# Shared-expert tiles read saved transposed halves instead of transposing again

### What is the reference?

```python
x = x + tanh(g_xattn) * xattn(layernorm(x), ctx, ctx, mask, bias)
xf = layernorm(x).reshape(-1, 256)                 # 4096 tokens
shared = sum(ffn(xf, sw1[i], sw2[i], sw3[i]) for i in range(2))
rw, sel = top_k(xf @ router_w.T + expert_bias, 2)
rw = softmax(rw)
combine = einsum('tk,tke->te', rw, one_hot(sel, 8))
out = sum over e of combine[:, e] * ffn(xf, w1[e], w2[e], w3[e])
x = x + tanh(g_ffn) * (out + shared)
# ffn(x, w1, w2, w3) = (silu(x @ w1.T) * (x @ w3.T)) @ w2.T
```

### Which lines change?

1. The order of the shared tiles becomes pairs 14, 15, 1, 3, 5, 7, 9, 11, 13. Pairs 14 and 15 are used straight from the high and low parts that the router has left in SBUF.
2. For the odd pairs 1 to 13 those parts are written to DRAM (`xparts`, two stores of 128 KB each) by the sync engine once split, and a shared tile of such a pair takes them back by two plain loads, into the buffers of parts, once the tile two before has finished its first products. `transpose_rows`, `split_high` and `split_low` are gone, and so are the row loads for shared tiles.
3. The last unit of the filled pairs' second product moves behind the first shared unit's first products.
4. The 7 tiles of 128 get places of their own: three buffers of 256 columns, two such tiles in each, in turn. The parts of the first two are loaded during expert tiles 4 to 11, one transposing DMA per tile; the other five wait for the expert tiles 30 and 31 and the first tile of 128. Their token places come in one load.

```diff
-PRE = (1, 3, 5, 7, 9, 11, 13, 14, 15)
+PRE = (14, 15, 1, 3, 5, 7, 9, 11, 13)
...
+        half_places = carve([HALF_TILES, 4], F32, 4)
...
+        xparts = nc.dram_tensor("xparts", (NPAIR // 2 - 1, 2, P, C * W), F16).ap()
...
+        def half_part(parts, h):
+            part = parts[(0, 0, 2, 2, 1, 1, 0)[h]]
+            return part[:, :, bass.ts(h % 2, P)]
...
+            def save_parts(n):
+                sp.wait_ge(rl_ready, n + 1)
+                sp.dma_start(xparts[n // 2, 0], flat(xh[2])).then_inc(parts_saved, 16)
+                sp.dma_start(xparts[n // 2, 1], flat(xl[2])).then_inc(parts_saved, 16)
...
                 if i >= NROW:
                     save_rows(i - NROW)
+                    if (i - NROW) % 2:
+                        save_parts(i - NROW)
...
-            def load_shared(r, pair):
-                if r < 2:
-                    sp.wait_ge(rt_mm, NPAIR - 1 + r)
-                else:
-                    sp.wait_ge(tr_mm, r - 1)
-                sp.dma_start(rows[r % 2][:, :, 0:D], xrows[pair]).then_inc(rows_in[r % 2], 16)
+            def load_shared(r):
+                p = r % 2
+                sp.wait_ge(h3_mm, last_unit(r - 2) + 1)
+                sp.dma_start(flat(xh[1 + p]), xparts[PRE[r] // 2, 0]).then_inc(shared_in[p], 16)
+                sp.dma_start(flat(xl[1 + p]), xparts[PRE[r] // 2, 1]).then_inc(shared_in[p], 16)
...
             save_rows(13)
-            sp.wait_ge(rows_saved[1], 16 * 7)
+            save_parts(13)
             save_rows(14)
-            sp.wait_ge(rows_saved[0], 16 * 8)
-            load_shared(0, PRE[0])
             save_rows(15)
...
+            def load_half(h, only=None):
+                at = FULL_TILES * W + h * P
+                if h in (2, 3):
+                    sp.wait_ge(h3_mm, last_unit(RH - 2) + 1)
+                elif h in (4, 5):
+                    sp.wait_ge(h3_mm, last_unit(RH - 1) + 1)
+                elif h == 6:
+                    sp.wait_ge(h3_mm, last_unit(RH) + 1)
+                for part, place in enumerate((xh, xl)):
+                    for c in range(C):
+                        if only is None or only == C * part + c:
+                            col = part * D + c * P
+                            sp.dma_start(half_part(place, h)[:, c, :], xslots16[at:at + P, col:col + P],
+                                         transpose=True).then_inc(half_parts_in[h], 16)
...
+            sp.dma_start(half_places, xsh.rearrange("t p d -> p t d")[:, :, D:RW]).then_inc(half_places_in, 16)
             load_rows(1)
             store_shared(8)
-            for t in range(2, SLOT_TILES):
+            for t in range(2, FULL_TILES):
                 load_rows(t)
+                if 4 <= t < 12:
+                    load_half((t - 4) // 4, t % 4)
+            for h in range(2, HALF_TILES):
+                load_half(h)
...
@@ rows_high (ScalarE)
                 elif n % 2 and n >= 3:
                     act.wait_ge(router_mm, n - 1)
+                    act.wait_ge(parts_saved, 32 * (n // 2))
...
@@ body (TensorE)
-                        if sect == "1":
-                            pe.wait_ge(tl_ready, r + 1)
+                        if sect == "1" and r < 2:
+                            pe.wait_ge(rl_ready, PRE[r] + 1)
+                        elif sect == "1":
+                            pe.wait_ge(shared_in[p], 32 * (r // 2))
+                        elif sect == "E":
+                            pe.wait_ge(parts_in[p], 64 * k + 64)
                         else:
-                            pe.wait_ge(parts_in[p], 64 * k + 64)
+                            pe.wait_ge(half_parts_in[r - RH], 64)
...
-                    if last and nxt == "1":
-                        transpose_rows(r + 1, 1 - p, (r + 1) // 2)
...
                     up(u, j % 2, p, own if sect == "E" else j // 2 * shared2, j % 2)
+                    if known(u) and u == 0:
+                        fill_down_of(8 * FILL - 1)
```

More of the change, by code:

```diff
@@ L305, in build @@
         route_const = sem("route_const")
[L306 to L309, removed]
+        shared_in = [sem("shared_in0"), sem("shared_in1")]
+        parts_saved = sem("parts_saved")
         route = sem("route")
@@ L319, in build @@
         places_in = [sem("places_in0"), sem("places_in1")]
+        half_parts_in = [sem(f"half_parts_in{h}") for h in range(HALF_TILES)]
+        half_places_in = sem("half_places_in")
         scattered = [sem(f"scattered{n}") for n in range(3)]
@@ L613, in _ @@
             load_chunk(SHARED_CHUNKS + 2)
+            sp.wait_ge(rows_saved[0], 16 * 8)
             sp.wait_ge(rows_saved[1], 16 * 8)
-            load_shared(1, PRE[1])
             for n in range(3):
                 load_srow(n)
-            load_shared(2, PRE[2])
+            sp.wait_ge(parts_saved, 32 * (NPAIR // 2 - 1))
+            load_shared(2)
             def store_pair(n):
@@ L632, in _ @@
                     r = 3 + SHARED_AFTER.index(w)
-                    load_shared(r, PRE[r])
+                    load_shared(r)
                 if m == 9:
@@ L643, in load_rows @@
                 r, p = t + RE, (t + RE) % 2
-                n, at = (W, t * W) if t < FULL_TILES else (P, FULL_TILES * W + (t - FULL_TILES) * P)
                 sp.wait_ge(h3_mm, last_unit(r - 2) + 1)
@@ L648, in load_rows @@
                         col = part * D + c * P
-                        sp.dma_start(place[1 + p][:, c, 0:n], xslots16[at:at + n, col:col + P],
+                        sp.dma_start(place[1 + p][:, c, :], xslots16[t * W:(t + 1) * W, col:col + P],
                                      transpose=True).then_inc(parts_in[p], 16)
@@ L652, in load_rows @@
                     sp.wait_ge(tile_meta, 3 * t - 3)
[L653 to L656, removed]
+                sp.dma_start(tile_places[p], xsv[t][:, :, D:RW]).then_inc(places_in[p], 16)
+            def load_half(h, only=None):
[12 more added lines that the diff above has]
+                                         transpose=True).then_inc(half_parts_in[h], 16)
             for n in range(3):
@@ L1081, in _ @@
             high_at = [SHARED_CHUNKS]
[L1083 to L1089, removed]
             def send_high(n):
@@ L1099, in send_high @@
                 A.activation(send16[n % 3][:, :, 0:D], srow[n % 3], ACT.Copy).then_inc(send_hi, 1)
-            split_high(0, 0)
             act.wait_ge(route, EXP_STEP)
@@ L1123, in body @@
                 for u, j, last in steps(r, sect):
-                    if last and nxt == "1":
-                        split_high(r + 1, 1 - p)
                     act.wait_ge(h1_mm, u + 1)
@@ L1522, in _ @@
             fill_down_of(u + 6)
[L1524 to L1539, removed]
             def ranks():
@@ L1580, in up_half @@
                         hi, lo = wparts[:, bass.ds(at + col, HID)], wparts[:, bass.ds(at + (col + CHUNK), HID)]
-                        mm(o, xh[1 + p][:, c, 0:P], hi, start=(c == 0), stop=False)
-                        mm(o, xl[1 + p][:, c, 0:P], hi, start=False, stop=False)
-                        last = mm(o, xh[1 + p][:, c, 0:P], lo, start=False, stop=(c == C - 1))
+                        mm(o, half_part(xh, u - UH)[:, c, :], hi, start=(c == 0), stop=False)
+                        mm(o, half_part(xl, u - UH)[:, c, :], hi, start=False, stop=False)
+                        last = mm(o, half_part(xh, u - UH)[:, c, :], lo, start=False, stop=(c == C - 1))
                     last.then_inc(done, 1)
@@ L2038, in best_expert @@
                 link(V.tensor_tensor(hot, ie, over_e(sel), ALU.is_equal))
[L2040 to L2044, removed]
             best_expert(0, lg)
@@ L2149, in tile_tokens @@
             def tile_tokens(t, p, turn):
-                dve.wait_ge(places_in[p], 16 * turn + 16)
-                n = 1 if known(t) and t >= FULL_TILES else 2
-                place = tile_places[p][:, 0:n, :]
+                if known(t) and t >= FULL_TILES:
+                    dve.wait_ge(half_places_in, 16)
+                    n, place = 1, half_places[:, t - FULL_TILES:t - FULL_TILES + 1, :]
+                else:
+                    dve.wait_ge(places_in[p], 16 * turn + 16)
+                    n, place = 2, tile_places[p]
                 V.tensor_copy(tile_id[:, bass.ds(t, 1), 0:n].rearrange("p a w -> p (a w)"), place[:, :, 0]).then_inc(tile_meta, 1)
@@ L2179, in body @@
                 for u, j, last in steps(r, sect):
-                    if last and nxt == "1":
-                        split_low(r + 1, 1 - p)
                     hidden(u, j % 2)
```

### What does the profiler show before the change?

The page is one execution under the profiler, slowest core; times in us unless marked ns, Lnnn a source line. Parts: engine busy times, 40 slices in busy tenths (PEclk is TensorE's granted clock), DMA queues, the critical chain, the costliest instruction groups (busy, mean ns, idle before and its releaser), DMA issues.

```text
span 885.1 us, 23749 instructions
## 1 busy us (share of the span) xinstructions
PE 802.6 (91%) x8741; PEld 692.6 (78%) x8742; DVE 539.3 (61%) x1202; ACT 458.7 (52%) x865; POOL 422.9 (48%) x441
## 2 busy tenths in 40 slices
PE   6787888999999999998999989999999999999773
PEld 4566677888888888887888878888888888888542
DVE  6687867878777787766886657644343343443321
ACT  5678978788888888763334333322222222222231
POOL 7356555556565665551068757013443334433322
PEclk9999999999999999999999999999999999999997
DMA  7754453344444442023067867435544554444432
GB/s 218 191 130 124 88 142 93 104 98 111 110 110 110 110 108 64 15 74 119 2 202 258 275 191 255 125 62 70 69 63 64 71 72 68 65 63 69 56 42 24
DMA packets 113478, 94.80 MB, mean 107 GB/s; under 512 B 59088, under 2 KB 103856, under 8 KB 113392
## 3 DMA queue, kind: packets, MB, share of 16 engines
q1 hardware_dynamic: 95680, 62.74, 29.8%
q0 software_dynamic: 16096, 28.75, 15.2%
q10 hardware_dynamic: 1616, 2.13, 0.7%
HBM read 34.24 MB, written 37.13 MB: 81 GB/s over the span
## 4 chain that ended last, share of the span: by engine, by line
PE 67%; DVE 12%; DMA 5%; ACT 5%; issue 5%; SPq 4%; POOL 0%; ACTq 0%; DVEq 0%; POOLq 0%
PE bank L1565 9%; PE bank L1566 9%; PE bank L1567 9%; PE bank L1614 4%; PE bank L1172 4%; PE bank L1616 4%; PE bank L1617 4%; SPq L649 3%; DMA arena<-xrows 3%; DVE arena L1753 2%; PE bank L1224 2%; PE bank L1364 2%; PE bank L1366 2%; PE bank L1365 2%; PE bank L1249 2%
## 5 line engine op out<-in xcount | busy, mean ns | idle before, releaser
L1565 PE MATMUL bank<-arena 128*128 128x256 f16 x800 | 218.9, 274 | 0.0
L1566 PE MATMUL bank<-arena 128*128 128x256 f16 x800 | 218.9, 274 | 0.0
L1567 PE MATMUL bank<-arena 128*128 128x256 f16 x800 | 218.8, 273 | 0.0
L816 POOL DMA_INDIRECT out<-arena x71 | 111.1, 1565 | 216.2 <-ACT arena L1113 199.0
L2059 DVE TENSOR_TENSOR arena<-arena,bank 128x512 f32<-128x512 f32 x107 | 73.6, 688 | 204.3 <-PE bank L1567 183.0
L693 POOL TENSOR_TENSOR arena<-arena 128x512 f16<-128x512 f32 x128 | 135.5, 1060 | 101.6 <-ACT arena L921 100.9
L1131 ACT ACTIVATE arena<-bank 128x512 f32<-128x512 f32 x107 | 63.8, 597 | 202.0 <-PE bank L1567 184.0
L1753 DVE TENSOR_REDUCE arena<-bank 128x4 f32<-128x512 f32 x128 | 87.7, 687 | 58.8 <-PE bank L1224 58.1
L1614 PE MATMUL bank<-arena 128*128 (+1 forms) x400 | 109.1, 273 | 2.1 <-DVE arena L2066 2.1
L1616 PE MATMUL bank<-arena 128*128 (+1 forms) x400 | 109.1, 273 | 0.0
L1617 PE MATMUL bank<-arena 128*128 (+1 forms) x400 | 109.1, 273 | 0.0
(11 more groups left out here) (215 smaller groups left out, 1900.7 us busy)
## 6 DMA issues: line engine op xcount, KB each, us to landing
arena<-arena SPq DMA_DIRECT2D x96, 128.0 KB, 3.8
xslots<-pad_row POOLq DMA_DIRECT2D x10, 1040.0 KB, 5.4
stage<-wall SPq DMA_DIRECT2D x20, 512.0 KB, 4.8
arena<-xrows SPq DMA_DIRECT2D x25, 256.0 KB, 4.6
arena<-wall SPq DMA_DIRECT2D x10, 512.0 KB, 5.5
arena<-ctxT SPq DMA_DIRECT2D x16, 256.0 KB, 3.6
xrows<-arena SPq DMA_DIRECT2D x16, 256.0 KB, 3.1
out<-xs SPq DMA_DIRECT2D x16, 256.0 KB, 5.1
```

Source lines behind the costliest of these rows:

```text
L816: G.indirect_dma_start(out, bass.IndirectOffsetOnAxis(ap=tile_id[:, t, w:w + 1], axis=0), ysb[p][:, w, :], None, compute_op=ALU.add).then_ ...
L1565: mm(o, hi, xh[1 + p][:, c, :], start=(c == 0), stop=False)
L1566: mm(o, hi, xl[1 + p][:, c, :], start=False, stop=False)
L1567: last = mm(o, lo, xh[1 + p][:, c, :], start=False, stop=(c == C - 1))
```

### How fast was the old version?

| | |
|---|---|
| time, median of 3 (lowest to highest) | 887.08 us (884.51 to 892.24) |
| the profiled execution: own time / span | 886.79 us / 885.1 us |
| mean granted TensorE clock | 0.985 |
| TensorE matmul busy | 802.6 us, 91% |
| VectorE / ScalarE / GpSimd busy | 539.3 / 458.7 / 422.9 us |
| share of the chain that ended last | PE 67%, DVE 12%, DMA 5%, ACT 5%, issue 5%, SPq 4% |

### Did it help?

Change in run time: -2.7%.

The changed kernel takes 862.49 us (median of 4 runs, 861.26 to 864.41), against 885.8 us before on the same chip (median of 4, 883.52 to 892.24). The ratio is 0.9727, with a 95% interval of 0.9672 to 0.9783: faster by 23 us. Its profiled execution has a span of 860.4 us, against 885.1 us.

What follows compares the result with a forecast made beforehand. The prediction took TensorE to bound the kernel and summed 887 - 14.5 (shared tiles) - 9 (tiles of 128) + 1 (costs) = 864.5 us, stated as 864 us, range 856 to 873.

Steps and rivals of the forecast that it cites:

- the removed transposes: Shared tiles: the transposes go, about 0.9 us for each group, seven groups counted, 6 us in all.
- the gain at the end: Tiles of 128, behind the expert tiles: 9.2 us of waits go, entered in the sum as 9 us.
- the cost of the new stores: Attention stage: fourteen stores, where the DMAs have room, and pair 15's split waiting for pair 13's store: 1 us.
- The waits for shared rows: Shared tiles: of TensorE's 7.7 us of waits nearly all go, 7 us, as loads are needed one unit later.
- The start of the routing: Start of the shared tiles: VectorE is spared the first split, but the last filled unit holds it: 1 to 2 us.
- The tiles of 128: DMA issues pace them at about 5.6 us per tile, TensorE needs 4.3; with two loaded beforehand, 9.2 us of waits go.
- the chain of stores behind them moves up by as much: Behind the tiles of 128: the chain of stores moves up by as much as the waits that go, 9.2 us.
- the strongest way to a slower kernel: Seven waits for split parts each hold the sync queue 5 us, 35 us in all, about 898 us; chance of slower 0.03.

### Why was the prediction right?

It was right in the time (864 us forecast, 862.49 measured) and in the main mechanisms. Three terms of its sum were off, and that they cancelled was luck: the clock behind the waits was left out, the removed transposes were priced at twice what they cost, and the gain at the end was put too high. A fourth, the cost of the new stores, is too small for these runs to tell.

**Main cause.** TensorE bounds the kernel and stood waiting for data in two stretches: 7.7 us for the rows of shared tiles, 9.2 us for the transposing loads of the tiles of 128. The change takes both waits away. The traces place 22.4 us of gain behind the attention stage, 15.1 in the shared tiles and 7.3 behind them; the waits, with the clock behind them, are about 17.5 of these.

**The waits for shared rows.** The prediction held that they would go, because the data is now needed one unit later, and counted 7 us. They went. With nothing changed but those loads issued one weight chunk earlier in the queue, the kernel before dropped from 885.86 to 875.34 us, and the shared tiles from 176.1 to 165.5 us. The step was too small, as it counted only idle time. The longest wait, 2.9 us, was followed by about 3.4 us of work at the lower clock (granted 0.50, 1.2 GHz), another 1.7 us, and five waits are each listed some 0.16 us too short, 0.8 us in all. With three of the loads made later, the waits grew to 21.7 us, the time to 904.91 us (one run), and the work at 0.50 behind four of the waits cost another 8.4 us. The Trainium skill, "TensorE: Matmul & The Clock Gate", "HAM oscillation — how this bites in real kernels", has such a cost behind waits for DMAs; the traces agree. That the later need is what brings the new loads in time is argued from the program, where they stand behind the same weight chunks as the old ones; no run parts it from the rest of the change.

**The transposes.** The prediction took 0.9 us for a group of four, 6 us in all. This is the term that was mis-sized most: it read the 0.66 us that the chain gives for a group as time up to its last member. It is the time to the modelled end of all four, and its last part overlaps the next matmul; from start to start a group takes 0.49 us (465.99 to 466.48 us in the trace of before). Eight groups put back into the changed kernel, with no loads or splits, lengthened the shared tiles by 3.0 us.

**The start of the routing.** Forecast 1 to 2 us sooner. From the router's last matmul to the routing's first step it took 4.7 us before (411.9 to 416.6) and 3.4 after (409.7 to 413.1): 1.3 us, as said.

The shared tiles then add up to 7.7 + 0.8 + 1.7 + 3.0 + 1.3 = 14.5 of 15.1 us; 0.6 us are not assigned.

**The tiles of 128.** The prediction said that the sync queue's issues paced them (5.6 us a tile against TensorE's 4.3), that loading two beforehand puts the queue ahead, and that 9.2 us go. TensorE's part happened: from the first matmul of the first of these tiles to the first matmul of the last it was 34.5 us before (827.5 to 862.0) and 25.6 after (810.2 to 835.8). The step that failed is "the chain of stores behind them moves up by as much". It moved up by 7.3 us: each scatter to the output waits for the last to land, and the landings in the changed kernel (837.98, 842.49, 847.09 and 851.53 us) lie about 4.5 us apart, just more than TensorE's pace now, 4.3 us a tile. With six of the seven scatters left out, the end of this stretch came another 6.2 us sooner. With this part alone on the kernel before, 885.54 us became 877.37, and the stretch fell by the same 7.3 us; with it alone undone, the stretch of the changed kernel grew by 7.8. The scatters add into the output, and the Trainium skill, "DMA: Bandwidth & Descriptors", "Rules for kernel authors", asks that an accumulating DMA be waited for before the same bytes are touched; no run here dropped that wait, so what it guards against isn't shown.

**The costs.** One microsecond was set down for fourteen more stores, and up to 35 us for the sync queue held up by them, as the strongest way to a slower kernel. All these stores start between the router's first and its last matmul (138.3 to 393.1 us in the changed kernel). That stretch took 296.2, 299.1, 297.6 and 297.7 us in four traces with the stores and 297.8, 297.9, 296.0 and 297.7 in four without. So 35 us are ruled out, and one microsecond can be neither seen nor excluded. The 2.2 us that the attention stage seems to have gained lie within the spread of executions and aren't the change's. That spread is wide: the router's last matmul starts between 409.4 and 421.3 us, and is at 418 us or later exactly where two VectorE instructions near 14 us took 7.6 us each or more, in place of 0.5 and 0.7. It says nothing about the change, but whole times of a few executions carry it.

So 14.5 us forecast for the shared tiles came out as 15.1, with 7 us of waits in place of 8.5, 6 us of transposes in place of 3.0 and nothing for the clock in place of 1.7; 9 us at the end came out as 7.3.

### What carries over to other kernels?

Where the bounding engine waits briefly but often for loads, look first at where those loads stand in the issuing queue: one position earlier was worth 10 us here, nearly half of the whole change. Price a group of matmuls from its start to the start of the next matmul, and a wait from where the next matmul could have started, not by the listed durations. And when a stage is made faster, compare its new pace with every serial chain beside it; here scatters at 4.5 us a tile had hidden behind loads at 5.6 us, and became the next limit. When medians of a few runs disagree with the sum of the parts, compare stretches of the traces, from a mark behind the part that varies.

### What did the runs show of the hardware?

- The lower clock after a wait: in the kernel before, a wait of 2.9 us was followed by 0.50 for about 3.4 us of work, 1.7 us lost. Waits of 5.4, 5.9, 6.6 and 2.5 us, in the trace with three loads made later, were followed by 3.8, 3.5, 6.1 and 3.4 us of work at 0.50, 8.4 us lost in all. In the trace with only the tiles of 128 changed, waits of up to 2.6 us were not followed by it. So the length of a wait alone did not settle it at 2.5 to 2.9 us.
- A float32 transpose of 128x128 on TensorE goes by at 0.11 to 0.12 us each in a row of four (0.44 to 0.49 us a group), about what a 16-bit matmul of 256 columns takes (0.11 us), although its own duration reads 0.27 us.
- A scatter that adds 128 rows of 1 KB into DRAM took 3.7 to 5.5 us to land at the end of the changed kernel, and some 4.5 us from one to the next when each waits for the last.
- A VectorE subtraction of 128x512 with a 16-bit result took 0.68 us in four traces and 7.6 us in the other four, at the same place of the program, while GpSimd filled memory beside it in all eight. In those with 7.6 us it ended with the fills to 0.1 us. Why is open.
